# GpSimd's long adds ordered after VectorE's selections in a vision tower

## What was changed

GpSimd gets a wait for a selection (`after_select`), put ahead of adds in its order. The add of the output bias becomes a function of its own with its own semaphore, for which `out_proj` waits. The orders within `pair` on GpSimd, TensorE and ScalarE are written anew, and two quarters of the first image's v and its third turn of scores are moved from the prologue into `pair`. No computation is added or left out. The diff, with the orders of TensorE and ScalarE cut to excerpts:

```diff
@@ TensorE, out_proj @@
                     pe.wait_ge(o_ready, m + 1)
+                    pe.wait_ge(hb_ready, m + 1)
@@ TensorE, pair: around the slot logits @@
...
-                qk(b + 1, 1)
+                qk(b + 1, 2)
                 turn_xf(b - 1)
-                qk(b + 1, 2)
-                turn_probs(b, 3)
                 qk(b + 1, 3)
                 slot_logits(b - 1)
                 qk(b + 1, 4)
                 turn_probs(b, 4)
...
+                turn_xf(b)
                 qk(b + 2, 3)
                 turn_probs(b + 1, 3)
                 qk(b + 2, 4)
+                slot_logits(b)
+                qk(b + 2, 5)
+                turn_probs(b + 1, 4)
+                mean_left(b + 2)
                 tokens(b + 3, 12, 16)
...
@@ TensorE, prologue @@
             vv(0, 1)
-            vv(0, 2)
-            vv(0, 3)
-            scores2(0, 2)
-            tokens(1, 0, 40)
+            tokens(1, 0, 32)
@@ ScalarE, pair: its beginning @@
                 exps(b - 1, 8)
+                take_result(b - 2)
+                copy_probs(b - 1, 7)
+                take_unit(b, U_V + 2)
                 copy_scores(b, 2)
-                take_up(b - 2)
-                take_result(b - 2)
+                take_unit(b, U_V + 3)
+                exps(b, 0)
                 copy_probs(b - 1, 8)
...
@@ GpSimd @@
                 for ic in range(2):
-                    P.tensor_scalar(xn[:, ic, :], h[:, ic, :], l_rstd[:, ic:ic + 1], l_nb[:, ic:ic + 1], ALU.mult, ALU.add)
+                    last = P.tensor_scalar(xn[:, ic, :], h[:, ic, :], l_rstd[:, ic:ic + 1], l_nb[:, ic:ic + 1], ALU.mult, ALU.add)
+                last.then_inc(xn_ready, 1)
+                pool.sem_clear(pool_step)
+
+            @existing
+            def add_out_bias(n):
                 if n > 2:
                     pool.wait_ge(h2_done, n - 2)
-                P.tensor_tensor(hb[n % 3][:], h[:], b_o[:], ALU.add).then_inc(xn_ready, 1)
-                pool.sem_clear(pool_step)
+                P.tensor_tensor(hb[n % 3][:], h[:], b_o[:], ALU.add).then_inc(hb_ready, 1)
+
+            @existing
+            def after_select(b, g):
+
+                pool.wait_ge(selected, copied(b, g))
@@ GpSimd, pair: the first image of the two @@
                 normalise(b - 1, 8)
+                after_select(b - 1, 8)
                 add_mean(b, 2)
+                normalise(b, 0)
+                after_select(b, 0)
                 add_mean(b, 3)
-                normalise(b, 0)
+                after_select(b, 1)
                 add_mean(b, 4)
+                normalise(b, 1)
+                patch_stats(b + 1)
                 sums_end(b + 2)
-                patch_stats(b + 1)
-                normalise(b, 1)
                 add_bias(b + 1)
+                after_select(b, 2)
+                add_mean(b, 5)
+                normalise(b, 2)
+                norm1(b + 1)
                 mean2(b - 1)
-                add_mean(b, 5)
-                norm1(b + 1)
-                normalise(b, 2)
+                add_out_bias(b + 1)
+                after_select(b, 3)
+                add_mean(b, 6)
+                normalise(b, 3)
                 norm2(b - 1)
-                normalise(b, 3)
-                add_mean(b, 6)
+                after_select(b, 4)
+                add_mean(b, 7)
+                normalise(b, 4)
+                add_mean(b, 8)
                 sums4(b + 3, 0, 0)
-                add_mean(b, 7)
                 sums4(b + 3, 0, 1)
-                normalise(b, 4)
+                after_select(b, 5)
                 sums2(b + 3, 0)
-                add_mean(b, 8)
+                normalise(b, 5)
+                slot_norm(b - 1)
                 sums8(b + 3, 0)
+                after_select(b, 6)
                 sums4(b + 3, 1, 0)
                 sums4(b + 3, 1, 1)
-                normalise(b, 5)
-                slot_norm(b - 1)
+                normalise(b, 6)
                 sums2(b + 3, 1)
                 sums8(b + 3, 1)
-                normalise(b, 6)
+                mask(b - 1)
+                after_select(b, 7)
                 add_mean(b, LSLOT)
                 add_mean(b + 1, 0)
...
```

More of the change, by code:

```diff
@@ L240, in tower @@
         pool_step = sem("pool_step")
-        dev1_done, xn_ready = sem("dev1_done"), sem("xn_ready")
+        dev1_done, xn_ready, hb_ready = sem("dev1_done"), sem("xn_ready"), sem("hb_ready")
         proj_mm, proj_out = sem("proj_mm"), sem("proj_out")
@@ L618, in pair @@
             def pair(b):
-                up(b - 2)
+                turn_probs(b - 1, 7)
+                tokens(b + 1, 32, 36)
+                vv(b, 2)
+                scores2(b, 2)
+                vv(b, 3)
+                tokens(b + 1, 36, 40)
+                turn_probs(b - 1, 8)
                 tokens(b + 1, 40, 44)
-                combine(b - 2)
-                turn_probs(b - 1, 8)
+                attend(b - 1, 2)
                 scores01(b, 3)
-                attend(b - 1, 2)
                 tokens(b + 1, 44, 48)
-                out_proj(b - 1, 0)
                 turn_probs(b, 0)
@@ L630, in pair @@
                 scores2(b, 5)
+                out_proj(b - 1, 0)
+                turn_probs(b, 1)
                 out_proj(b - 1, 1)
                 tokens(b + 2, 0, 4)
-                turn_probs(b, 1)
                 scores01(b, 6)
-                tokens(b + 2, 4, 16)
+                tokens(b + 2, 4, 8)
+                turn_probs(b, 2)
+                tokens(b + 2, 8, 16)
                 turn_tokens(b + 1)
                 tokens(b + 2, 16, 20)
-                turn_probs(b, 2)
-                tokens(b + 2, 20, 24)
                 qk(b + 1, 0)
+                turn_probs(b, 3)
+                qk(b + 1, 1)
                 scores2(b, 8)
-                qk(b + 1, 1)
+                qk(b + 1, 2)
                 turn_xf(b - 1)
-                qk(b + 1, 2)
-                turn_probs(b, 3)
                 qk(b + 1, 3)
@@ L650, in pair @@
                 qk(b + 1, 5)
+                tokens(b + 2, 20, 24)
+                mean_left(b + 1)
                 scores01(b + 1, 0)
-                mean_left(b + 1)
+                mean_scores(b + 1)
+                turn_cd(b - 1)
+                turn_probs(b, 5)
                 tokens(b + 2, 24, 28)
[L654 to L657, removed]
+                mix(b - 1)
                 spread_mean(b + 1)
-                tokens(b + 2, 32, 36)
-                mix(b - 1)
+                down(b - 1)
                 scores_left(b + 1)
-                down(b - 1)
                 turn_probs(b, 6)
                 vv(b + 1, 0)
-                tokens(b + 2, 36, 40)
+                up(b - 1)
+                tokens(b + 2, 28, 32)
+                combine(b - 1)
                 vv(b + 1, 1)
-                up(b - 1)
-                tokens(b + 2, 40, 44)
-                combine(b - 1)
                 turn_probs(b, 7)
+                tokens(b + 2, 32, 36)
                 vv(b + 1, 2)
@@ L673, in pair @@
                 vv(b + 1, 3)
-                tokens(b + 2, 44, 48)
-                mean_squares(b + 2)
+                tokens(b + 2, 36, 40)
                 scores01(b + 1, 3)
                 turn_probs(b, 8)
+                tokens(b + 2, 40, 44)
                 turn_probs(b, LSLOT)
+                tokens(b + 2, 44, 48)
                 attend(b, 0)
-                tokens(b + 3, 0, 4)
+                mean_squares(b + 2)
+                scores2(b + 1, 5)
                 turn_probs(b + 1, 0)
                 attend(b, 1)
-                scores2(b + 1, 5)
-                tokens(b + 3, 4, 8)
+                tokens(b + 3, 0, 4)
                 attend(b, 2)
-                tokens(b + 3, 8, 12)
-                turn_tokens(b + 2)
                 scores01(b + 1, 6)
                 turn_probs(b + 1, 1)
+                out_proj(b, 0)
+                turn_tokens(b + 2)
+                out_proj(b, 1)
+                turn_probs(b + 1, 2)
+                tokens(b + 3, 4, 8)
                 qk(b + 2, 0)
-                out_proj(b, 0)
+                attend(b + 1, 0)
                 qk(b + 2, 1)
-                turn_probs(b + 1, 2)
+                tokens(b + 3, 8, 12)
                 qk(b + 2, 2)
-                attend(b + 1, 0)
-                out_proj(b, 1)
+                turn_xf(b)
                 qk(b + 2, 3)
@@ L699, in pair @@
                 qk(b + 2, 4)
+                slot_logits(b)
+                qk(b + 2, 5)
+                turn_probs(b + 1, 4)
+                mean_left(b + 2)
                 tokens(b + 3, 12, 16)
-                qk(b + 2, 5)
                 scores2(b + 1, 8)
-                mean_left(b + 2)
                 tokens(b + 3, 16, 20)
-                turn_xf(b)
                 mean_scores(b + 2)
-                turn_probs(b + 1, 4)
-                slot_logits(b)
+                turn_probs(b + 1, 5)
                 tokens(b + 3, 20, 24)
+                turn_cd(b)
                 spread_mean(b + 2)
```

(208 more changed lines are left out.)

## The computation

```python
dots = jnp.einsum('bhid,bhjd->bhij', q, k) * scale[None, :, None, None]
se = dots.mean(axis=1, keepdims=True)
dots = jnp.where(diag, neg_inf, dots)
top_k = int(n * 0.75)
_, idx = jax.lax.top_k(dots, top_k)
...
dots = jnp.where(keep, dots, neg_inf) + se
attn = jax.nn.softmax(dots, axis=-1)
out = jnp.einsum('bhij,bhjd->bhid', attn, v)
...
return out @ w_out + b_out
```

## The kernel as it stood

| | |
|---|---|
| time, median of 3 | 4909.05 us (4908.81 to 4910.57) |
| the profiled execution, time / span | 4908.37 us / 4906.6 us |
| VectorE busy | 4728.4 us (96%) |
| TensorE busy | 4421.7 us (90%) |
| ScalarE busy | 3142.3 us (64%) |
| GpSimd busy | 2888.7 us (59%) |
| chain that ended last | VectorE 62%, TensorE 29% |

### One profiled run, no edit

How to read it: one execution, slowest core, us unless ns; L and a number is a source line. 1 busy time by engine, 2 the same in 40 slices (tenths; PEclk the granted TensorE clock), 3 DMA queues, 4 the chain that set the end, 5 groups by cost and what they waited for, 6 DMA issues and landing times.

```text
span 4906.6 us, 100851 instructions
## 1 busy us (share of the span) xinstructions
PE 4421.7 (90%) x27908; PEld 3580.4 (73%) x27908; DVE 4728.4 (96%) x23859; ACT 3142.3 (64%) x9261; POOL 2888.7 (59%) x5052
## 2 busy tenths in 40 slices
PE   5899999999999999999999999999999999999986
PEld 4777777777777777777777777777777777777764
DVE  2899999999999999999999999999999999999996
ACT  2666666666666666666666666666666666666653
POOL 3656656656556656556556566556566566566553
PEclk8899999999999999999999999999999999999996
DMA  4110111111101111111111101111101111111100
GB/s 96 20 23 12 23 16 19 23 22 13 23 14 22 23 18 18 23 13 22 23 14 22 23 12 23 23 12 23 23 12 23 23 12 23 21 14 23 14 3 4
DMA packets 164399, 99.43 MB, mean 20 GB/s; under 512 B 62642, under 2 KB 163356, under 8 KB 163612
## 3 DMA queue, kind: packets, MB, share of 16 engines
q1 hardware_dynamic: 163836, 92.98, 14.7%
HBM read 82.51 MB, written 9.63 MB: 19 GB/s over the span
## 4 chain that ended last, share of the span: by engine, by line
DVE 62%; PE 29%; issue 5%; ACT 3%; POOL 1%; SPq 1%; DMA 0%; POOLq 0%; DVEq 0%; ACTq 0%
DVE sc L1520 30%; DVE m L1516 26%; PE TOKB L365 8%; DVE z L1531 4%; PE PROJ L403 4%; PE AVB L526 3%; PE PROJ L413 2%; PE PTB L509 2%; PE MISC L537 2%; ACT x_side L793 1%; PE PROJ L497 1%; PE PROJ L437 1%; PE PROJ L440 1%; DVE mn L1531 1%; ACT x_side L802 1%
## 5 line engine op out<-in xcount | busy, mean ns | idle before, releaser
L1520 DVE MATCH_REPLACE8 sc<-m,sc 128x196 f32<-128x196 f32 x7104 | 2378.6, 338 | 0.0
L1516 DVE MAX8 m<-sc 128x8 f32<-128x196 f32 x7104 | 2162.3, 343 | 86.1 <-ACT xs L882 61.3
L1273 POOL TENSOR_TENSOR rv<-rs,mone 128x2 f32<-128x2 f32 (+1 forms) x608 | 422.1, 694 | 983.4 <-ACT z L890 983.4
L890 ACT ACTIVATE z<-z,mn 128x196 f32<-128x196 f32 x1184 | 533.7, 453 | 393.0 <-DVE mn L1531 390.6
L1265 POOL TENSOR_TENSOR xs<-xs,se 128x392 f32<-128x392 f32 x576 | 595.0, 1033 | 291.7 <-ACT xs L882 287.6
L365 PE MATMUL TOKB<-w_tok,xw 128*98 128x193 f32 x3072 | 656.5, 362 | 103.5 <-ACT ys L827 89.8
L365 PE MATMUL TOKB<-w_tok,x_side 128*98 128x193 f32 x3072 | 718.4, 377 | 0.0
L365 PEld LDWEIGHTS TOKB<-w_tok,x_side 128*98 128x98 f32 x3072 | 667.7, 305 | 49.7 <-issue 47.1
L365 PEld LDWEIGHTS TOKB<-w_tok,xw 128*98 128x98 f32 x3072 | 577.3, 256 | 165.2 <-issue 155.1
L403 PE MATMUL PROJ<-xnT,w_qkv 96*128 96x196 f32 x3072 | 582.3, 333 | 0.6 <-ACT xnT L844 0.6
L1276 POOL TENSOR_SCALAR z<-z,rv 128x196 f32<-128x196 f32 x1184 | 500.5, 435 | 60.6
(11 more groups left out here) (183 smaller groups left out, 7323.3 us busy)
## 6 DMA issues: line engine op xcount, KB each, us to landing
xw<-in_x SPq DMA_DIRECT2D x384, 182.0 KB
out_tokens<-o SPq DMA_DIRECT2D x64, 147.0 KB
xw<-in_x SPq DMA_DIRECT2D x384, 7.0 KB
w_tok<-in_wcorner SPq DMA_DIRECT2D x1, 2304.0 KB
ql<-qT SPq DMA_DIRECT2D x128, 6.0 KB, 1.9
w_qkv<-in_wqkv SPq DMA_DIRECT2D x1, 1728.0 KB
xw<-in_wcenter SPq DMA_DIRECT2D x1, 1152.0 KB
qT<-in_wqt SPq DMA_DIRECT2D x1, 576.0 KB
```

The lines of the kernel that those rows point to most:

```text
L890: last = A(z[i][:, j, :], z[i][:, j, :], ACT.Exp, bias=mn[i][:, j:j + 1], scale=-1.0, accum_out=rs[i][:, j:j + 1])
L1273: step(P.tensor_tensor(rv[i][:, 0:cols], rs[i][:, 0:cols], mone[:, 0:cols], ALU.pow), 1)
L1516: V.max(top[:, t, :], sc[i][:, j, :]).then_inc(steps, 1)
L1520: V.match_replace(out=sc[i][:, j, :], in_to_replace=top[:, t, :], in_values=sc[i][:, j, :], imm_value=-BIG).then_inc(steps, 1)
```

## Forecast, written ahead of the run

VectorE was taken to set the time; seven tenths of 127 us lost in its endings, some 90 us, off 4909 gave about 4819 us. It predicted 4820 us, between 4785 and 4880, faster with 0.83.

## On the chip

Run time went down by 1.8%.

The changed kernel took 4821.02 us (median of 4, 4817.54 to 4827.63) against 4909.26 us beside it: a ratio of 0.9821, 95% interval 0.9804 to 0.9838. The profiled execution has a span of 4815.8 us against 4906.6, 90.8 us less.

A forecast was written before the change was run, and what follows sets the result against it.

The forecast's parts named there:

- VectorE bounds the kernel, and only its own instructions can give time back: VectorE from 80 to 4840 us: waits for slot logits only 16.5 us, so only shorter VectorE instructions make it faster.
- 127 us are lost to GpSimd: The instruction ending each tile on VectorE: mean 447 ns less 340 ns, times 1184, some 127 us lost to GpSimd.
- Seven tenths of it, 90 us, go away: The loss in the endings: GpSimd's work mostly fits before the next pair, so seven tenths, some 90 us, is removed.
- It is the score adds that are moved out of the way, and square sums are among what still slides in: GpSimd: 1033 ns score adds start right after a selection; norms, square sums and bias adds still slide into endings sometimes.
- The slot logits return a few microseconds of 16.5: VectorE's waits for slot logits: earlier logits may return a few of the 16.5 us.
- The moved output bias costs nothing, as it is the same add: GpSimd's output bias add: moving it was to cost nothing, the add being the same.
- The way to end slower: late scores make VectorE wait in each turn, 4990 us: TensorE hands over scores late; VectorE waits some 0.3 us in 576 turns, 170 us against 90 gained; slower 0.10.

## Looking back

### Why the prediction was right in size and wrong in its parts

The main cause of the 88 us is that GpSimd's long adds no longer hold up the instruction that ends each tile's selection on VectorE, the engine that sets the time. Its 1184 instances, called endings here, went from 489.1 to 425.0 us, 64.1 of the 90.8 us by which the profiled spans differ. Another 25.5 us are shorter waits of VectorE for slot logits and scores. A single wait for a selection, put into the kernel before ahead of the square sums of one turn, shows the main cause by itself: it gained some 35 us, and that turn's endings lost 0.1 us over the run, against 40.7 in the trace of the kernel before.

The forecast of 4820 us met 4821.02 us by luck: two of its terms missed, and the misses cancelled.

- *VectorE bounds the kernel, and only its own instructions can give time back.* Mostly right: in nine traces of the two kernels and their variants the span is 4284.7 to 4286.9 us plus the endings and VectorE's idle time ahead of MAX8 and of the slot logits. But that idle time moves with the orders, too, and gave 25.5 us.
- *127 us are lost to GpSimd.* Right in size: the endings took 120.8 us beyond their median of 347 ns. MAX8 and MATCH_REPLACE8 run beside GpSimd's long adds without loss: the 997 MAX8 of that trace that lie wholly inside one averaged 342 ns, the others 343, and MATCH_REPLACE8 339 and 338.
- *Seven tenths of it, 90 us, go away.* This term was mis-sized: 64 us, about half. The score adds were taken to start right after a selection and so to be done over 6 us ahead of the next endings. In the changed kernel they still cost 30.4 us, against 40.4 before: the largest part, 22 us, falls into turn 4 of each pair's second image, where the add is behind the previous image's second norm in GpSimd's order, and in the case looked at began 0.07 us after the first of the two endings. The bias adds, which met no ending before, now cost 21 us.
- *It is the score adds that are moved out of the way, and square sums are among what still slides in.* The wrong way round. The square sums cost 78 us before and 3 after; the score adds 40 and 30. Eleven waits ahead of the score adds alone, in the old orders, gained 12 us, and the sums that they delayed fell into endings.
- *The slot logits return a few microseconds of 16.5.* Mis-sized the other way: all 16.5 went. With 1.5 us of the wait for the last image's logits, behind all selections, and 7.5 us of the waits for scores it makes 25.5 us. Which edit did it stays open. With the new orders and no wait for a selection these short waits were gone, too; but TensorE's new order is not the only way, as in the old orders eleven waits ahead of score adds left 0.7 us of them, while twelve waits ahead of score adds and square sums raised them to 26.6 us.
- *The moved output bias costs nothing, as it is the same add.* Not for that reason: it took 10.3 us in endings where it now stands. But with the add put back in the norm the endings took 435.3 us against 425.0, as score adds slid into them instead, so that nothing is seen to be lost by the move; the two were run on different chips, and a few microseconds either way stay open.
- *The way to end slower: late scores make VectorE wait in each turn, 4990 us.* It did not happen with the change; after the start-up VectorE waits for nothing until the tail but a few microseconds for the left-over tiles. The new orders without the waits came close, at 4970 us, though for the most part in another way: the endings took 533.4 us, and only 47.5 us were waits for scores.

Neither half of the change gives its gain alone: the new orders without waits were 1.8% slower than the kernel before, twelve waits in the old orders 0.8% faster, both halves together 1.8% faster. Other placings of waits in the old orders were not run.

The Trainium skill (SBUF — State Buffer, "SBUF: two separate sides") says that a GpSimd instruction that reads SBUF and a VectorE instruction with two inputs there contend for a pair of ports that is an exclusive lock, and that whichever starts first holds it for its whole instruction. The traces agree: in the changed kernel an ending begun 0.07 us ahead of an add took its usual 0.35 us and the add 1.15 in place of 1.02, while the next ending took 1.16 us.

### What to carry to other kernels

Look at the spread of one instruction's durations, not only its mean: 339, 347 and 1178 ns as minimum, median and maximum of the endings before showed that something held it up, and the other engine's row at those instants showed what. Count the loss by neighbour before choosing what to move; the largest adds (595 us of score adds) were not those that collided most. A semaphore keeps an instruction from being early; that it is not late either must come from the order, and a wait that is put ahead of one group of adds can push the next group into an ending, as the waits ahead of score adds alone did with the square sums.

### What the runs showed of the hardware that was not expected

An add that comes up between two endings back to back mostly gets in between them: in the kernel before one that began 0.17 us ahead of the second ending made that one 1.17 us long. Of the 44 score adds, square sums and bias adds of that trace that began during the first ending of two, where that one was not held up, 35 did so; the other nine waited for both endings and took 1.4 us each.

An ending can also wait for two GpSimd instructions in a row, and the first need not have two inputs. In the new orders without waits (timeline, GpSimd and VectorE):

```profile
2413.83 0.98 POOL L1300 TENSOR_SCALAR xf<-h,f_f,f_nb 98x192 f32<-98x192 f32 x2
...
2414.38 1.63 DVE L1535 CUSTOM_DVE_ANT_0 z<-sc,xs 128x196 f32<-128x196 f32 x1
2414.78 1.01 POOL L1266 TENSOR_TENSOR xs<-xs,se 128x392 f32<-128x392 f32 x1
...
2415.94 0.35 DVE L1535 CUSTOM_DVE_ANT_0 z<-sc,xs 128x196 f32<-128x196 f32 x1
```
